# Attention with the values by token: two pairs projected at once, passed through DRAM, and the keys mixed in quarters

## The chip, the cores and the metric

The kernel runs on one core of a Trainium2 chip. Its time is the device time of one execution in microseconds (us). Of the kernel before there are three timed runs, with a median of 3061.31 us (3059.88 to 3065.31), and one profiled execution.

## What is computed

A language model's tower on 4096 tokens with width 256, in three stages: a transformer of six layers, one attention layer (the one changed here), and a mixture of experts. The attention layer works on 2 sequences of 2048 tokens with 16 heads of width 64. Cut to what matters:

```python
h = h + attn(layernorm(h))                     # 2 sequences x 2048 tokens x 256
q, k, v = x @ w_q, *split(x @ w_kv)            # 16 heads of 64
# heads 0 to 3: each bucket of 32 tokens looks at its neighbours too
dots = einsum('bnie,bnje->bnij', q_buckets, look_around(k_buckets))   # 32 x 96
local_out = softmax(dots) @ look_around(v_buckets)
# heads 4 to 15: each bucket also sees one mixed from all 64 buckets
feats = concat([q_buckets.sum(2), k_buckets.sum(2)])     # 64 buckets x 128
R = softmax(relu(feats @ sort_w))                        # 64 x 64
bk_r, bv_r = R @ k_buckets, R @ v_buckets                # mixed keys and values
dots2 = q_buckets @ concat([bk_r, k_buckets]).T * 64 ** -0.5          # 32 x 64
sink_out = softmax(dots2) @ concat([bv_r, v_buckets])
out = concat([local_out, sink_out]) @ w_out + b_out
```

## The kernel before

The five compute engines are TensorE (PE), VectorE (DVE), ScalarE (ACT), GpSimd (POOL) and SyncE (SP, which here only issues transfers). Each has its own instruction list in the function `attention`, and they wait for one another by semaphores.

A unit of work is a pair of heads, so that two heads of 64 fill 128 partitions. A sequence has 8 pairs: 2 with the look-around (called local: 12 value blocks, softmax in 4 units) and 6 with the mixed buckets (called sort: softmax in 2 units). The helper `pairs` (L764) runs `start(b)` for each sequence and then `body(i, n, local, then)` for each of its pairs, in hardware loops; `then` names the next pair, whose projection is put into this pair's body to cover its softmax. So the order of the work is written by hand, engine by engine.

`start(b)` does the layer norm: VectorE copies x into a buffer (L1160), TensorE transposes it to token-major (L973), VectorE takes the statistics, ScalarE normalises (L871), TensorE transposes back (L988), and the result is split into a high and a low part, y_hi (ScalarE, L877) and y_lo (VectorE, L1165). Every large product is fp32 made of three matmuls on such parts (`passes`, L1001).

For a pair, `project` (L1006) makes queries, keys and values, channels in the partitions: 12 blocks of 512 tokens with 6 matmuls each, 72 in all. GpSimd splits the weights (L826 to L834) and, for a sort pair, copies the values with the tokens in another order (v_by_t, L849). `turn` (L1018) transposes 128x128 tiles so that tokens or buckets stand in the partitions: 64 transposes for a sort pair. The bucket sums are two VectorE reductions (L1273), the logits two small products. Their softmax goes to r_two, and TensorE transposes it into r_diag. The mixing (L1097) is 64 fp32 matmuls of 128 columns: two of its four units make mixed keys, two mixed values, with k_bk and v_bk stationary. VectorE (L1221) and ScalarE (L920) each copy half of every unit out of PSUM. The mixed values are then transposed once more. The scores (L1061), the softmax (VectorE L1242 to L1260, ScalarE L934) and the attention product (L1124) follow, then the output projection (L1139 on) with three passes, whose result VectorE adds to x (L1287).

PSUM has two tensors of four banks: `ring` for projections, transposes and the output, `quad` for scores, mixing and the attention product.

## Time and profile before

| | before |
|---|---|
| median of 3 runs | 3061.31 us |
| profiled execution, its span | 3062.67 us, 3060.9 us |
| granted TensorE clock, mean over the span | 0.96 |
| PE busy | 2831.1 us, 92% |
| DVE busy | 1995.7 us, 65% |
| ACT busy | 1548.1 us, 51% |
| POOL busy | 659.5 us, 22% |

The attention stage lies between 1355.3 and 2346.5 us of the span, from its first copy of x (L1160) to its last addition to x (L1287). Busy times say how long an engine worked; the wait that ends last in a stage says what bounds it. The stages before and after are untouched.

### The profile page before, as it was taken

How to read it: one execution, taken by the hardware profiler on the slowest of the kernel's cores; microseconds unless marked ns; L12 is line 12 of the kernel's file. 1: busy time of each engine (PE TensorE's matmuls, PEld its weight loads, DVE VectorE, ACT ScalarE, POOL GpSimd, SP SyncE). 2: the span in 40 equal slices, each digit the busy share in tenths (PEclk: the TensorE clock that was granted, in tenths of full speed). 3: DMA queues.
4: the chain of work that ended last, by engine and by line, in shares of the span. 5: the costliest groups of instructions: out<-in, count | busy, mean ns of one | idle time of the engine just before them, and what ended most of it. 6: DMA issues, size and time to landing. Idle time of an engine off the chain costs nothing. (4 is left out here: it accounts for less than half of the span.)

```text
span 3060.9 us, 56814 instructions
## 1 busy us (share of the span) xinstructions
PE 2831.1 (92%) x21302; PEld 2463.7 (80%) x21302; DVE 1995.7 (65%) x3190; ACT 1548.1 (51%) x2565; POOL 659.5 (22%) x526
## 2 busy tenths in 40 slices
PE   5999999999999999968999977899996999999997
PEld 4788888888888888856788766787885888899997
DVE  3577777777777777775767664876676434455452
ACT  1556655555665555645455544455543423355542
POOL 4111111111111111130201100111012144135443
PEclk8999999999999999978999998999997799999998
DMA  7100000000000000000000000000001212133331
GB/s 166 56 11 10 11 10 11 10 10 8 10 10 10 10 10 10 7 14 1 17 9 8 15 8 9 9 9 15 8 8 49 66 37 40 41 98 94 92 91 25
DMA packets 55482, 86.87 MB, mean 28 GB/s; under 512 B 8839, under 2 KB 35310, under 8 KB 55368
## 3 DMA queue, kind: packets, MB, share of 16 engines
q1 hardware_dynamic: 32816, 62.31, 6.4%
q0 software_dynamic: 16560, 16.89, 3.8%
q10 hardware_dynamic: 5992, 6.12, 0.6%
q8 instruction: 76, 1.25, 0.2%
q14 instruction: 38, 0.31, 0.0%
HBM read 62.30 MB, written 28.27 MB: 30 GB/s over the span
## 5 line engine op out<-in xcount | busy, mean ns | idle before, releaser
L309 ACT ACTIVATE t_h<-t_ps_h,t_b 128x512 f32<-128x512 f32 x384 | 266.0, 693 | 475.0 <-issue 392.0
L584 DVE TENSOR_TENSOR t_h_lo<-t_h,t_h_hi 128x512 fp32r<-128x512 f32 x384 | 264.7, 689 | 138.5 <-ACT t_h_hi L310 137.4
L423 PE MATMUL t_ps_h<-t_a_hi,t_w_hi 128*128 128x512 f32 x768 | 313.9, 409 | 12.3 <-ACT t_h_hi L310 10.5
L424 PE MATMUL t_ps_h<-t_a_hi,t_w_lo 128*128 128x512 f32 x768 | 301.4, 392 | 0.0
L436 PE MATMUL t_ps_y<-t_h_hi,t_w_hi 128*128 128x512 f32 x768 | 300.8, 392 | 0.0
L437 PE MATMUL t_ps_y<-t_h_hi,t_w_lo 128*128 128x512 f32 x768 | 299.6, 390 | 0.0
L310 ACT ACTIVATE t_h_hi<-t_ps_h,t_b 128x512 fp32r<-128x512 f32 x384 | 264.3, 688 | 0.0
L1694 PE MATMUL e_ps<-e_f_hi,e_w_hi 128*128 (+2 forms) x704 | 251.6, 357 | 0.0
L1695 PE MATMUL e_ps<-e_f_lo,e_w_hi 128*128 (+2 forms) x704 | 249.0, 354 | 0.0
L1696 PE MATMUL e_ps<-e_f_hi,e_w_lo 128*128 (+2 forms) x704 | 249.0, 354 | 0.0
L428 PE MATMUL t_ps_h<-t_a_lo,t_w_hi 128*128 128x512 f32 x768 | 237.4, 390 | 0.0
L440 PE MATMUL t_ps_y<-t_h_lo,t_w_hi 128*128 128x512 f32 x768 | 237.0, 390 | 0.0
L423 PEld LDWEIGHTS t_ps_h<-t_a_hi,t_w_hi 128*128 128x128 f32 x768 | 144.9, 189 | 55.9 <-ACT t_h_hi L310 32.6
L1260 DVE STREAM_TRANSPOSE a_p_diag<-a_scratch 32x1024 f32<-32x1024 f32 (+1 forms) x160 | 180.8, 1130 | 8.8 <-PE a_quad L1124 5.9
L1002 PE MATMUL a_ring<-a_y_hi,a_w_hi 128*128 128x512 f32 x384 | 162.0, 422 | 26.1 <-ACT a_q_t L888 11.9
L428 PEld LDWEIGHTS t_ps_h<-t_a_lo,t_w_hi 128*128 128x128 f32 x768 | 144.4, 188 | 32.5
L440 PEld LDWEIGHTS t_ps_y<-t_h_lo,t_w_hi 128*128 128x128 f32 x768 | 144.4, 188 | 31.1
L436 PEld LDWEIGHTS t_ps_y<-t_h_hi,t_w_hi 128*128 128x128 f32 x768 | 144.4, 188 | 31.1
L437 PEld LDWEIGHTS t_ps_y<-t_h_hi,t_w_lo 128*128 128x128 f32 x768 | 144.5, 188 | 30.7
L1124 PE MATMUL a_quad<-a_p_diag,a_v_tok 128*64 128x128 f32 x2048 | 140.4, 282 | 30.9 <-DVE a_p_diag L1260 30.9
L1124 PEld LDWEIGHTS a_quad<-a_p_diag,a_v_tok 128*64 128x64 f32 x2048 | 132.2, 141 | 43.6 <-issue 43.6
L1936 DVE TENSOR_TENSOR e_g_lo<-e_g,e_g_hi 128x512 fp32r<-128x512 f32 (+1 forms) x120 | 103.6, 863 | 94.7 <-ACT e_g_hi L1642 94.7
(273 smaller groups left out, 6918.3 us busy)
## 6 DMA issues: line engine op xcount, KB each, us to landing
e_w_stage<-in_we SPq DMA_DIRECT2D x64, 384.0 KB, 3.1
t_w_stage<-in_wf SPq DMA_DIRECT2D x56, 256.0 KB, 2.6
a_w_stage<-in_wa SPq DMA_DIRECT2D x17, 512.0 KB, 3.5
rows_for<-t_fill ACTq DMA_DIRECT2D x5, 910.0 KB
e_xr<-rows_for SPq DMA_DIRECT2D x7, 650.0 KB
out<-e_ht SPq DMA_DIRECT2D x8, 512.0 KB, 3.2
out<-e_yo POOLq DMA_DIRECT2D x8, 512.0 KB
t_a<-in_wqo SPq DMA_DIRECT2D x6, 512.0 KB, 5.6
```

The source lines that it names most:

```text
L309: act.activation(h32[:, m % 2, :], ps_h[:, m % 2, :], ACT.Relu, bias=b1[:, l, m:m + 1])
L310: act.activation(h_hi[:, m, :], ps_h[:, m % 2, :], ACT.Relu, bias=b1[:, l, m:m + 1]).then_inc(h_hi_ready, 1)
L423: pe.matmul(ps_h[:, m % 2, :], w1(w_hi, par, kc, m), a_hi[:, b, kc, :], start=(kc == 0), stop=False)
L424: pe.matmul(ps_h[:, m % 2, :], w1(w_lo, par, kc, m), a_hi[:, b, kc, :], start=False, stop=False)
L428: mm = pe.matmul(ps_h[:, m % 2, :], w1(w_hi, par, kc, m), a_lo[:, b, kc, :], start=False, stop=(kc == DC - 1))
L436: pe.matmul(ps_y[:, oc, :], w2(w_hi, par, k, oc), h_hi[:, k, :], start=(k == 0), stop=False)
L437: pe.matmul(ps_y[:, oc, :], w2(w_lo, par, k, oc), h_hi[:, k, :], start=False, stop=False)
L440: mm = pe.matmul(ps_y[:, oc, :], w2(w_hi, par, k, oc), h_lo[:, k, :], start=False, stop=(k == FC - 1))
L584: dve.tensor_tensor(h_lo[:, m, :], h32[:, m % 2, :], h_hi[:, m, :].bitcast(F32), ALU.subtract).then_inc(h_lo_ready, 1)
L1124: mm = pe.matmul(quad[r * DH:(r + 1) * DH, tile // GT, (tile % GT) * P:(tile % GT + 1) * P], values[local][w][:, tile, r * DH:(r + 1) * DH ...
L1694: pe.matmul(out, lhs[0], rhs[0], start=start, stop=False, skip_group_check=check)
L1695: pe.matmul(out, lhs[0], rhs[1], start=False, stop=False, skip_group_check=check)
```

## The change

The attention function is written anew as straight-line code, one list per engine, without hardware loops. What it does, for a sort pair unless another is named:

- Queries and keys are still projected pair by pair, 48 matmuls. The values are projected by token, for two pairs at once (`project_values`, in the step of every odd pair and ahead of pairs 0 and 8): 128 tokens of y are stationary and the weights of two pairs, 256 columns, move; 96 matmuls of 256 columns for two pairs. Every block holds tokens 16 apart (partition p has tokens 16p to 16p+15), so y_hi, y_lo and q_t are written with a stride.
- These values go to DRAM in one piece per pair (`write_own`), 8 KB per partition, and come back by tiles of 128 tokens in pieces of 512 bytes: 1 MB for a sort pair (`read_values`), 3 MB for a local pair, whose neighbours are read with a shift of 32 tokens (`shifted_values`). These reads wait until the attention product of the pair before is done. The mixed values go through DRAM too (`write_mixed`, `read_mixed`, 1 MB each).
- All transposes but the 16 of the keys go, and so does GpSimd's copy v_by_t.
- The bucket sums are four fp32 matmuls of the weights with y summed by bucket (y_sum, made once per sequence by VectorE in the layer norm).
- The keys are mixed by 64 matmuls of 64x64 over 64 columns, all four banks of `quad` at once; only VectorE reads them (`read_mixed_keys`, behind the softmax of both units). The values are mixed by 4 fp32 matmuls of 512 columns, bank by bank, each when VectorE has read that bank's keys; ScalarE reads them.
- The copy of x ahead of the layer norm goes, and the output of pair i-1 is projected behind the first two units of scores of pair i.

The core of the diff:

```diff
+    v_mixed = k_bk
+    own_rows = nc.dram_tensor("a_own_rows", (2, SEQ + 2 * BK, P), F32, kind="Internal").ap()
+    mixed_rows = nc.dram_tensor("a_mixed_rows", (SEQ, P), F32, kind="Internal").ap()
...
+        def shifted_values(i):
+            for dest, at, which in ((v_by_tile[0], 0, 0), (k_bk, BK, 0), (v_by_tile[1], 2 * BK, 1)):
+                by_tile = own_rows[i % 2, at:at + SEQ].rearrange("(t p) c -> p t c", p=P)
+                for half in (slice(0, ST // 2), slice(ST // 2, ST)):
+                    sp.dma_start(dest[:, half], by_tile[:, half]).then_inc(v_moved[which], 16)
...
+            for ab in range(2):
+                sp.dma_start(own_rows[ab, BK:BK + SEQ].rearrange("(p m) c -> p m c", m=ST), v_two[:, ab]).then_inc(v_written, 16)
+        def write_mixed(n):
+            sp.wait_ge(mix_read, n * 4 + 4)
+            sp.dma_start(mixed_rows.rearrange("(p m) c -> p m c", m=ST), v_mixed[:]).then_inc(mixed_written, 16)
+        def read_values(i):
+            by_tile = own_rows[i % 2, BK:BK + SEQ].rearrange("(t p) c -> p t c", p=P)
+            for half in (slice(0, ST // 2), slice(ST // 2, ST)):
+                sp.dma_start(v_by_tile[0][:, half], by_tile[:, half]).then_inc(v_moved[0], 16)
+        def read_mixed(i):
+            sp.wait_ge(mixed_written, (sort_number(i) + 1) * 16)
+            by_tile = mixed_rows.rearrange("(t p) c -> p t c", p=P)
+            for half in (slice(0, ST // 2), slice(ST // 2, ST)):
+                sp.dma_start(v_by_tile[1][:, half], by_tile[:, half]).then_inc(v_moved[1], 16)
...
+        sp.wait_ge(v_read, 8)
+        write_own()
+        sp.wait_ge(v_written, written_by(0))
+        sp.wait_ge(fwd_done, SG)
+        shifted_values(0)
...
+                    sp.dma_start(sort_w[:], io["sort_w"][(n + 1) % SORT_PAIRS]).then_inc(sort_loaded, 16)
+            if with_values(i):
+                sp.wait_ge(v_read, (nxt // 2) * 8 + 8)
+                if nxt + 2 < N:
+                    sp.wait_ge(wv_ready, nxt // 2 + 1)
+                    sp.dma_start(wv_stage[:], io["wv"][(nxt // 2 + 1) % (PAIRS // 2)]).then_inc(wv_loaded, 16)
+                for w in range(2):
+                    sp.wait_ge(v_moved[w], moved_by(i, w))
+                write_own()
+            if mixes(nxt):
+                sp.wait_ge(v_moved[1], moved_by(i, 1))
+                write_mixed(sort_number(nxt))
+            sp.wait_ge(pv_done, units_before(nxt))
+            sp.wait_ge(v_written, written_by(nxt // 2))
+            if mixes(nxt):
+                read_values(nxt)
+                read_mixed(nxt)
+            else:
+                if nxt % PAIRS == 0:
+                    sp.wait_ge(fwd_done, nxt // PAIRS * SG + SG)
+                shifted_values(nxt)
...
-                act.activation(y_hi[:, :, g * G:(g + 1) * G], quad[:, (g % 2) * 2:(g % 2) * 2 + 2, :], ACT.Copy).then_inc(y_hi_ready, 1)
...
+                    ins = act.activation(q_t[:].rearrange("p (q m) -> p m q", m=ST)[:, 4 * g:4 * g + 4, :],
+                                         src.rearrange("p (m q) -> p m q", m=4), ACT.Copy)
...
+        def read_mixed(n):
+            act.wait_ge(r_turned, n + 1)
+            act.activation(r_t[:], quad[:, 3, 2 * P:3 * P], ACT.Copy).then_inc(r_ready, 1)
+            for h in range(2):
+                ins = act.activation(r_wide[:, :, :, h], quad[:, 3, 3 * P:4 * P].rearrange("p (r u) -> p r u", r=2), ACT.Copy, scale=halves[:, h:h + 1])
+            ins.then_inc(r_ready, 1)
+            for at in range(4):
+                act.wait_ge(mix_done, n * 8 + (at + 5))
+                r, first = at // 2, (at % 2) * 8
+                act.activation(v_mixed[:, first:first + 8, r * DH:(r + 1) * DH], quad[:, at, :].rearrange("p (m c) -> p m c", c=DH), ACT.Copy).then_inc(mix_read, 1)
...
+            if mixes(nxt):
+                read_sums(n)
+                read_projection(nxt, 0)
+                exponent(i, 1)
+                read_logits(n)
+                read_projection(nxt, 1)
+                sorting_exponent(n)
+                read_turned(nxt)
+                if with_values(i):
+                    read_values(nxt // 2)
+                read_mixed(n)
...
+        def project_values(d):
...
+                for k in range(2):
+                    m = 2 * j + k
+                    for kc in range(DC):
+                        ys = [y[:, kc, m * P:(m + 1) * P] for y in (y_hi, y_lo)]
+                        mm = passes(ring[:, j % 4, k * D:(k + 1) * D], ys, (wv_hi[:, kc, :], wv_lo[:, kc, :]), kc == 0, kc == DC - 1)
+                mm.then_inc(v_done, 1)
...
+            for kind in range(2):
+                for kc in range(DC):
+                    mm = pe.matmul(quad[:, 3, kind * NB:(kind + 1) * NB], w_stage[:, kind, kc * P:(kc + 1) * P], y_sum[:, kc, :],
+                                   start=(kc == 0), stop=(kc == DC - 1))
+            mm.then_inc(sums_done, 1)
...
+            for k in range(2):
+                tr = pe.transpose(quad[:, 3, (2 + k) * P:(3 + k) * P], r_two[:, k, :], ident[:])
+            tr.then_inc(r_turned, 1)
+            pe.wait_ge(turned_read, n * 4 + 4)
+            for half in range(2):
+                pe.wait_ge(r_ready, n * 2 + half + 1)
+                for m in range(8):
+                    for h in range(2):
+                        for r in range(2):
+                            rows = slice(h * NB, (h + 1) * NB)
+                            mm = pe.matmul(quad[r * DH:(r + 1) * DH, half * 2 + h, m * NB:(m + 1) * NB],
+                                           k_bk[rows, half * 8 + m, r * DH:(r + 1) * DH], r_t[rows, r * NB:(r + 1) * NB], start=True, stop=True)
+                mm.then_inc(mix_done, 2)
+            pe.wait_ge(v_read, (i // 2) * 8 + 8)
+            for r in range(2):
+                for half in range(2):
+                    pe.wait_ge(keys_mixed, n * 4 + (r * 2 + half + 1))
+                    mm = pe.matmul(quad[:, r * 2 + half, :].rearrange("p (m c) -> p m c", c=DH), r_wide[:, r].rearrange("p u h -> p (u h)"),
+                                   v_two[:, i % 2, half * 8:half * 8 + 8, r * DH:(r + 1) * DH], start=True, stop=True)
+                    mm.then_inc(mix_done, 1)
...
+                out(i - 1)
+            if local:
+                scores(i, 2)
+                scores(i, 3)
+                project(nxt, 0)
+                attend(i, (0,))
+                project(nxt, 1)
+                attend(i, (1,))
+                if with_values(i):
+                    project_values(nxt // 2)
+                attend(i, (2, 3))
+                if mixes(nxt):
+                    bucket_sums(nxt)
...
+                turn(nxt)
+                if with_values(i):
+                    project_values(nxt // 2)
+                mix(nxt)
+            elif nxt < N:
+                normalise(nxt // PAIRS)
+                project_values(nxt // 2)
+                project(nxt, 0)
+                project(nxt, 1)
+            attend(i, (0, 1))
+        out(N - 1)
...
+        for i in range(N):
+            nxt, local = i + 1, is_local(i)
+            less_maximum(i, 0)
+            if i:
+                add_out(i - 1, 0, 8)
+            less_maximum(i, 1)
+            if nxt < N and nxt % PAIRS == 0:
+                normalise(nxt // PAIRS)
+            probabilities(i, 0)
+            if mixes(nxt) and not local:
+                sorting(sort_number(nxt))
+            probabilities(i, 1)
+            if local:
+                for u in (2, 3):
+                    less_maximum(i, u)
...
+            if mixes(nxt) and not local:
+                read_mixed_keys(sort_number(nxt))
+            low_attended(i)
+            if mixes(nxt) and local:
```

TensorE at the mixing of a sort pair, before: four units of mixing, then the mixed values are transposed (v_bk holds the values by bucket, a_scratch the mixed ones), then the scores.

```order
L1082 MATMUL a_ring<-a_ident,a_r_two 128x128
L44 ISA
L1097 MATMUL a_quad<-a_r_diag,a_k_bk 64x128 x32
L44 ISA
L1097 MATMUL a_quad<-a_r_diag,a_v_bk 64x128 x16
L44 REGISTER_ALU
L1097 MATMUL a_quad<-a_r_diag,a_v_bk 64x128 x16
L1101 REGISTER_ALU
L1029 MATMUL a_ring<-a_ident,a_scratch 128x128 x4
```

The same place after (v_two holds the values of two pairs by token):

```order
L1209 MATMUL a_ring<-a_ident,a_keys 128x128 x16
L1227 MATMUL a_quad<-a_ident,a_r_two 128x128 x2
L1236 MATMUL a_quad<-a_r_t,a_k_bk 64x64 x64
L1243 MATMUL a_quad<-a_v_two,a_r_wide 128x512 x4
L1294 MATMUL a_quad<-a_p_diag,a_v_by_tile 64x128 x64
L1273 MATMUL a_quad<-a_keys,a_q_t 32x64 x128
```

The mixing of the next pair now stands ahead of the attention product (L1294) of the current one, which waits behind it in TensorE's list.

VectorE at the same place, before: the softmax of the sorting matrix (r_two), four copies of mixed keys and values, then the softmax of the scores.

```order
L1217 TENSOR_SCALAR a_r_two<-a_r_log,a_r_small 128x64 x2
L1220 ISA
L1221 COPY a_keys<-a_quad 128x512
L1220 REGISTER_ALU
L1221 COPY a_keys<-a_quad 128x512
L1220 REGISTER_ALU
L1221 COPY a_scratch<-a_quad 128x8x64
L1220 REGISTER_ALU
L1221 COPY a_scratch<-a_quad 128x8x64
L1235 REGISTER_ALU
L1242 TENSOR_REDUCE a_s_small<-a_scratch 128x16
```

And after:

```order
L1449 STREAM_TRANSPOSE a_p_diag<-a_scratch 32x32x32 x4
L1455 TENSOR_REDUCE a_r_small<-a_r_log 128x1
L1457 TENSOR_SCALAR a_r_small<-a_r_small 128x1
L1459 RECIPROCAL a_r_small<-a_r_small 128x1
L1461 TENSOR_SCALAR a_r_two<-a_r_log,a_r_small 128x128
L1462 TENSOR_SCALAR a_r_two<-a_r_log,a_r_small 128x128
L1439 TENSOR_REDUCE a_s_small<-a_scratch 128x16
L1441 RECIPROCAL a_s_small<-a_s_small 128x16
L1443 TENSOR_TENSOR a_scratch<-a_scratch,a_s_small 128x1024
L1449 STREAM_TRANSPOSE a_p_diag<-a_scratch 32x32x32 x4
L1469 COPY a_keys<-a_quad 128x8x64 x4
L1476 TENSOR_TENSOR a_att_lo<-a_quad,a_att_hi 128x512 x4
```

The copies of the mixed keys (L1469) now stand behind the whole second unit of the softmax (L1439 to L1449).

## Rows read from the trace of the kernel before

**Rows 1.** Windows: us, then busy us and instructions of each engine, clock, DMA share, GB/s
```profile
1522.50:1577.90 55.40, 51.45 (x686) 44.59 (x683) 37.96 (x41) 28.91 (x46) 7.57 (x5) 1.00 0.04 12
1355.30:1386.70 31.40, 13.90 (x65) 12.23 (x65) 22.91 (x62) 13.38 (x25) 13.62 (x13) 0.55 0.10 34
1386.70:1408.30 21.60, 20.91 (x88) 16.93 (x88) 0.55 (x2) 10.31 (x15) 2.23 (x2) 0.88 0.00 1
2294.00:2346.50 52.50, 35.12 (x593) 32.01 (x589) 32.49 (x41) 18.13 (x30) 4.20 (x6) 0.87 0.03 12
```

**Rows 2.** Timeline of GpSimd (start, us, idle before): output projections of pairs 6 and 9 done
```profile
1799.24 0.40 POOL L832 CAST a_wo_hi<-a_w_stage 128x256 fp32r<-128x256 f32 x1 [6.80 <-PE a_ring L1004]
2017.44 0.40 POOL L832 CAST a_wo_hi<-a_w_stage 128x256 fp32r<-128x256 f32 x1 [8.69 <-PE a_ring L1004]
```

**Rows 3.** Timeline of TensorE in one sort pair
```profile
2159.02 0.39 PE L1004 MATMUL a_ring<-a_y_hi,a_w_lo 128*128 128x512 f32 x1
2160.38 0.39 PE L1004 MATMUL a_ring<-a_y_hi,a_w_lo 128*128 128x512 f32 x1
2186.10 1.99 PE L1029 MATMUL a_ring<-a_ident,a_v_by_t 128*128 128x128 f32 x16
2189.96 3.71 PE L1097 MATMUL a_quad<-a_r_diag,a_k_bk 128*64 128x128 f32 x64 [1.71 <-ACT a_r_diag L916]
2200.20 5.69 PE L1061 MATMUL a_quad<-a_keys,a_q_t 64*32 64x64 f32 x256
2217.93 3.74 PE L1124 MATMUL a_quad<-a_p_diag,a_v_tok 128*64 128x128 f32 x64 [0.47 <-DVE a_p_diag L1260]
```

**Rows 4.** Timeline of TensorE in the experts: matmuls of 256 columns, eight apart
```profile
2703.15 0.28 PE L1744 MATMUL e_ps<-e_w_hi,e_g_hi 128*128 128x256 f32 x1
2704.09 0.28 PE L1744 MATMUL e_ps<-e_w_hi,e_g_hi 128*128 128x256 f32 x1
```

**Rows 5.** An fp32 matmul of the tower by its line (ns, least/median/most; two records each)
```profile
L372 PE MATMUL t_ps_h<-t_a x48: 379/380/634, 14.5 to 47.9; 128*128 128x256 f32 x48
```

**Rows 6.** Timeline of VectorE in one sort pair
```profile
2191.97 0.69 DVE L1221 COPY a_keys<-a_quad 128x512 f32<-128x512 f32 x1 [4.92 <-PE a_quad L1097]
2207.61 1.21 DVE L1242 TENSOR_REDUCE a_s_small<-a_scratch 128x16 f32<-128x1024 f32 x1
2210.00 1.21 DVE L1250 TENSOR_REDUCE a_s_small<-a_scratch 128x16 f32<-128x1024 f32 x1
2217.81 1.22 DVE L1250 TENSOR_REDUCE a_s_small<-a_scratch 128x16 f32<-128x1024 f32 x1
2225.63 2.29 DVE L1273 TENSOR_REDUCE a_sums<-a_q_t 128x64 f32<-128x2048 f32 x1
2234.58 4.87 DVE L1287 TENSOR_TENSOR x<-a_ring,x 128x512 f32 x8
```

**Rows 7.** Timeline of ScalarE in the same pair
```profile
2193.71 0.60 ACT L920 ACTIVATE a_keys<-a_quad 128x512 f32<-128x512 f32 x1 [1.15 <-PE a_quad L1097]
2195.46 1.07 ACT L920 ACTIVATE a_scratch<-a_quad 128x512 f32<-128x512 f32 x1 [1.15 <-PE a_quad L1097]
2203.26 1.71 ACT L928 ACTIVATE a_scratch<-a_quad 128x1024 f32<-128x1024 f32 x1 [1.35 <-PE a_quad L1061]
```

**Rows 8.** DMA queues (packets, MB, share of 16 engines' span), and issues of SP
```profile
q1 hardware_dynamic: 32816, 62.31, 6.4%
q0 software_dynamic: 16560, 16.89, 3.8%
q10 hardware_dynamic: 5992, 6.12, 0.6%
...
t_w_stage<-in_wf SPq DMA_DIRECT2D x56, 256.0 KB, 2.6
a_w_stage<-in_wa SPq DMA_DIRECT2D x17, 512.0 KB, 3.5
```

**Rows 9.** Windows across a pause of TensorE in the first local pair
```profile
1434.00:1436.00 2.00, 0.27 (x1) 0.27 (x2) 1.86 (x4) 1.65 (x3) 0.00 (x0) 1.00 0.00 0
1436.00:1438.00 2.00, 2.00 (x7) 1.53 (x7) 1.93 (x4) 1.87 (x4) 0.00 (x0) 0.58 0.00 0
```

More of the change, by code:

```diff
@@ L790, in _ @@
         sp.dma_start(w_stage[:], io["wa"][0]).then_inc(w_loaded, 16)
[L792 to L804 removed]
+        sp.dma_start(wv_stage[:], io["wv"][0]).then_inc(wv_loaded, 16)
@@ L855, in _, with normalise @@
-        pairs(pool, start, body)
+        pool.memset(v_by_tile[0][:, 0, :], 0.0).then_inc(pads_ready, 1)
+        split_weights(1)
+        split_value_weights(1)
+        for i in range(1, N):
+            if i + 1 < N:
+                split_weights(i + 1)
+            split_out_weights(i)
+            if i % 2 == 0 and i + 2 < N:
+                split_value_weights(i // 2 + 1)
     @block.scalar
     def _(act):
-        def start(b):
+        def normalise(b):
             def root(g):
@@ L958, in _, with read_values, read_sums @@
-        pairs(act, start, body)
+        def read_values(d):
+            for j in range(8):
+                act.wait_ge(v_done, d * 8 + (j + 1))
+                if j == 0 and d:
+                    act.wait_ge(v_written, written_by(d - 1))
+                act.activation(v_two[:, :, 2 * j:2 * j + 2, :], ring[:, j % 4, :].rearrange("p (m a c) -> p a m c", m=2, a=2), ACT.Copy).then_inc(v_read, 1)
+        def read_sums(n):
+            act.wait_ge(sums_done, n + 1)
+            act.activation(sums[:], quad[:, 3, 0:2 * NB].rearrange("p (k u) -> p k u", k=2), ACT.Copy).then_inc(sums_read, 1)
@@ new lines, in turn, with logits @@
+        def turn(i):
+            n = sort_number(i)
+            pe.wait_ge(proj_read, i * 8 + 8)
+            for c in range(4):
+                if with_values(i - 1) and is_local(i - 1):
+                    pe.wait_ge(v_read, i // 2 * 8 + (c + 5))
+                for k in range(4):
+                    t = 4 * c + k
+                    tr = pe.transpose(ring[:, c, k * P:(k + 1) * P], own_keys[:, t * P:(t + 1) * P], ident[:])
+                tr.then_inc(turned, 1)
+        def logits(i):
+            n = sort_number(i)
+            pe.wait_ge(sums_read, n + 1)
@@ new lines, in logits, with mix @@
+                pe.matmul(quad[h, 3 - r, 2 * NB:3 * NB], sums[h, 1, :], sort_w[h, 1, :], start=False, stop=True).then_inc(logits_done, 1)
+        def mix(i):
+            n = sort_number(i)
+            pe.wait_ge(r_two_done, n + 1)
+            for k in range(2):
[12 more added lines that the diff above has]
+            pe.wait_ge(v_read, (i // 2) * 8 + 8)
+            for r in range(2):
+                for half in range(2):
[3 more added lines that the diff above has]
+                    mm.then_inc(mix_done, 1)
@@ new lines, in attend @@
+            v = [v_by_tile[0], k_bk, v_by_tile[1]] if local else v_by_tile
+            for w in range(2):
+                pe.wait_ge(v_moved[w], moved_by(i, w))
+            for u in units:
+                k = units_before(i) + u
+                pe.wait_ge(s_read, units_before(i) + min(u + 3, U) if local else units_before(i + 1))
+                if mixes(i + 1) and not local:
+                    pe.wait_ge(mix_read, sort_number(i + 1) * 4 + 2 + 2 * u)
+                elif u == 0 and not local and i + 1 < N:
+                    pe.wait_ge(y_summed, (i + 1) // PAIRS * SG + SG)
+                pe.wait_ge(p_ready, k + 1)
@@ L1145, in body @@
                        (att_hi[:, cols], att_lo[:, cols]), True, True).then_inc(out_done, 1)
-            if then and not then[1]:
-                logits(i, then[0])
-        pairs(pe, start, body)
+        normalise(0)
+        project_values(0)
+        project(0, 0)
+        project(0, 1)
+        for i in range(N):
+            nxt, local = i + 1, is_local(i)
+            scores(i, 0)
+            scores(i, 1)
+            if i:
+                out(i - 1)
[9 more added lines that the diff above has]
+                attend(i, (2, 3))
+                if mixes(nxt):
+                    bucket_sums(nxt)
+                    turn(nxt)
+                    logits(nxt)
+                    mix(nxt)
+                continue
+            if mixes(nxt):
+                bucket_sums(nxt)
+                project(nxt, 0)
+                logits(nxt)
+                project(nxt, 1)
+                turn(nxt)
+                if with_values(i):
+                    project_values(nxt // 2)
+                mix(nxt)
+            elif nxt < N:
+                normalise(nxt // PAIRS)
+                project_values(nxt // 2)
+                project(nxt, 0)
+                project(nxt, 1)
+            attend(i, (0, 1))
```

729 lines of the change are left out of this document (362 added, 367 removed).

## The prediction

> **What bounds the kernel now.** The page's shares first: TensorE is busy 92% of the span, and the attention stage, the only one touched, takes 991.2 us of it (1355.3 to 2346.5). Then windows by stage [rows 1]. Five sort pairs follow each other from 1522.5, where GpSimd is released by the first of their output projections, to 1799.24 [rows 1, 2], so a sort pair takes 276.7/5 = 55.4 us. In one of them TensorE is busy 51.45 us, VectorE 37.96, ScalarE 28.91, at clock 1.00. TensorE is the bound, so a pair gets shorter by what leaves TensorE, until VectorE's chain becomes the longer. The other 437 us are edges: layer norm with its first projection (31.4 + 21.6 us, clocks 0.55 and 0.88), local pairs, a last pair without cover (52.5 us, TensorE busy 35.12 of it).
>
> **What a sort pair costs TensorE, before and after.** Six projection matmuls of 512 columns take 1.36 us (starts 2159.02 and 2160.38, [rows 3]), 0.227 each. Before, in us: projection 72 x 0.227 = 16.4; turns 64 x 0.118 = 7.5 (1.99 for 16 with the last one's tail); mixing 2 x 3.71 less tails = 7.2; scores 5.7; attention product 2 x 3.7 = 7.4; output 24 x 0.227 = 5.5; logits and r_two 0.6. Sum 50.3, near the 51.45 busy.
>
> After:
> - Queries and keys 48 x 0.227 = 10.9. Values: 96 matmuls of 256 columns at (2704.09 - 2703.15)/8 = 0.118 [rows 4] = 11.35 for two pairs, all in the odd steps. That is 5.65 a pair for 5.45 before: no gain.
> - Turns 1.9 for 7.5.
> - Key mixing: 64 matmuls of 64x64 tiles over 64 columns, two records each. Nearest is the scores' row, 256 records in 5.69, 22 ns each [rows 3]: 128 x 22 ns = 2.8. If only two tiles of the array overlap as in the old mixing (3.71 us for 64 records of 128 columns, 58 ns; half the columns, 29 ns), 3.6; if four overlap, 1.8.
> - Value mixing: an fp32 record of 256 columns lasts 379 ns [rows 5], what an fp32r matmul of 512 columns lasts (0.39, [rows 3]), so it takes 2 cycles a column and spaces 0.21; 4 matmuls x 2 records x 512 columns = 3.4 us. Together 6.2 for 7.2.
> - Bucket sums 4 fp32 matmuls, some 1.0 with their fp32 weight loads. They take 2.29 us and a second, slower reduction from VectorE [rows 6].
>
> Sum after: 10.9 + 5.65 + 1.9 + 6.2 + 1.0 + 0.7 + 5.7 + 7.4 + 5.5 = 44.9. TensorE alone would give 10.5 us a pair, but the order and VectorE's chain take some back.
>
> **A sort step on the new lists.** T is the start of the scores of pair i. The scores of unit 0 take 2.9, ScalarE's read of them 1.71 [rows 7]: VectorE starts at 4.8. Subtracting the maximum takes 2.4 (2207.61 to 2210.00, [rows 6]), adding the output 4.9, the second maximum 2.6 with a hand-over: 15.0. A unit of probabilities takes 7.8 (2210.00 to 2217.81, and again to 2225.63): 22.8. Then the sorting matrix, with a wait for ScalarE's exponential behind its reads of the keys: 25.8. Second unit 33.6. Then the four key copies of 0.69: 34.3, 35.0, 35.7, 36.4.
>
> *Even i (no value projection):* TensorE has scores 5.7, output 5.5, sums, queries, logits, keys, turn, r_two and key mixing, over at 29.9. It then waits: the first value matmul needs the first bank of keys read, at 34.4. That is the wait that the change adds, and behind it in TensorE's list stand the four value matmuls and the whole attention product of pair i, whose probabilities were ready at 33.6. Values to 37.8, attention product to 45.3. A pause of 4.5 us costs more than itself: after one of some 2 to 3 us the granted clock goes from 1.00 to 0.58 while TensorE works again [rows 9], near its lower level of 1.2 GHz of 2.4. The 21.6 us after a cold start average 0.88 [rows 1], which is 5.2 us at half speed, 2.6 lost. So 48.
>
> *Odd i:* the values fill the pause. TensorE: turn over at 26.8, values 38.2, r_two 39.2, keys 42.0, value mixing (keys' copies keep pace) 45.4, attention 52.9. TensorE-bound.
>
> Steps 2 to 6 are three even and two odd: 3 x 48 + 2 x 52.9 = 249.8 for 276.7, so -26.9; in the second sequence (2017.44 to 2294.00, 276.6) -26.8. ScalarE reads values and mixed values beside this, GpSimd only splits weights: no end.
>
> **Transfers.** A queue-10 packet of 1.02 KB takes 0.6% x 16 x 3060.9 us / 5992 = 49 ns, one of queue 0, of the same size, 112 ns, one of queue 1 of 1.9 KB 95 ns [rows 8]. The new reads are pieces of 512 bytes, for which there is no row: I take 49 ns, the nearest row's packet unshortened; by bytes it would be 25, and queue 0's 112 is the far end. 1 MB has 128 pieces for each of 16 engines: 6.3 us, and a fixed 1.7 (512 KB land in 3.5, 256 KB in 2.6: 1.8 per 512 KB). 3 MB then 20.5; the contiguous write of 2 MB 4 x 1.8 + 1.7 = 8.9. In a sort step the reads start with T, behind the mixed write of 5.3, and end near T + 20, before 34: hidden even at 112 ns. In local pairs they aren't.
>
> The Trainium skill, DMA: Bandwidth & Descriptors, in Specifications, says that transfers reach line rate from 512 B. By that rule the pieces go by bytes; queues 1 and 10, where 1.9 and 1.02 KB cost in proportion, agree above 1 KB, and no row tests 512 bytes.
>
> **The edges, from the stage's start (1355.3).**
> - Layer norm and values. The strided y_hi and y_lo cost more (ScalarE 1.07 for 0.60 where it writes strided, [rows 7]; eight such halves on each of two engines), y_sum adds some 1.2 a group, the copy of x goes: 31.4 + 7 = 38.4. Values 11.35 + 2.6 cold = 52.4, queries and keys 63.3. SP writes the values only when the eight projection blocks are done, though they were ready at 52.4: 63.4 + 8.9 = 72.3, the read of 3 MB to 92.8. TensorE could begin the attention product of pair 0 at about 79: a wait of 14 us.
> - Pair 0 then needs 11.2 (12 blocks, 1.5 x 7.4), keys 5.45, 1 of hand-overs, 2.6 cold: 113.1. Its buffers are free only then: 3 MB for pair 1 until 133.7, of which its scores, an output and queries cover all but 1. Pair 1 with 11.35 of values: 161.5. Then, uncovered, sums, turn, logits, softmax, key mixing, copies and value mixing in series, 16: pair 2 starts at 177.5, and the output of pair 1 is done at 188.8, against 167.2 (1522.5 - 1355.3) before: **+21.6**.
> - From the output of pair 6 (438.6) on: layer norm 38.4 with no attention work beside it, values 14, queries and keys 10.9, attention product 8.7 (to 510.6), the reads of pair 8 behind it to 531.2 (TensorE ready at 530.2), then as above without the cold part: pair 10 starts at 613.3, the output of pair 9 ends at 624.6. 186.0 for 218.2 (1799.24 to 2017.44): **-32.2**, since two turns, a copy and the hardware loop's hand-overs go.
> - The last pair: pair 15 starts at 863.1, pair 14's output is done at 874.4, then softmax, attention product and output of pair 15, 33.2, to 907.6. Before, 52.5, since its mixing stood there: **-19.3**.
>
> Sum: +21.6 - 26.9 - 32.2 - 26.8 - 19.3 = -83.6. 3062.7 - 83.6 = 2979.1 for the profiled execution; this lies 1.4 above the median, so **2978**.
>
> **Rivals.**
> 1. *Transfers by bytes and no lost clock.* 25 ns a piece make 3 MB 11.3 us: the first wait shrinks by 9.2, the three others by 1. If the clock holds in the six even steps, 15.6 less; four tiles in key mixing, 1.0 less in the four odd steps and two serial places: 6. Each alone 2966, 2962, 2972, all together 2944. For it: packets on two queues in proportion to bytes [rows 8]. Against it: TensorE's 4.5 us pause is longer than the one in [rows 9]. The Trainium skill's TensorEngine Tiling (Array Packing), in The Solution, has 64x64 as four independent tiles; the scores' 22 ns, already on small tiles, doesn't reach half of the old mixing's 29, so the row bears it out in part only.
> 2. *The hand-overs cost 3 us more a step.* A step passes through ScalarE some fifteen times in a fixed order, and one late read moves all that follow; before, 4 of 55.4 us were idle with a looser order. Ten steps x 3: 3008.
> 3. *Slower: dear pieces.* At 112 ns, 3 MB take 44.7, 24.2 more at each of the local pairs 0, 1, 8 and 9, where nothing covers it: +97, 3075. It decides from 103 ns on (83.6/4 = 20.9 more for each 3 MB). For it: 1.02 KB packets at that price exist; against it: they belong to GpSimd's queue 0, which no new read uses.
> 4. *The change does nothing to the bound* (VectorE's 38 us a pair and its waits end the steps at 55 after all): 3060. Against it: VectorE loses at least 4.6 us of sums a pair (2 x 2.29) and all its waits in a step are counted above.
>
> **Chances.** Forecast 0.40, rival 1 0.27, rival 2 0.22, rival 3 0.08, rival 4 0.03. The range, 2935 to 3025, takes in the first three. A measurement tells 0.2% (6 us) from no change: faster 0.89, same 0.02, slower 0.09.
>
> **What would show it.** Right: sort steps of about 48 and 53 us in turn; in the even ones TensorE idle 4 to 5 us ahead of the first value matmul, released by VectorE's key copy, and a clock under 1 behind it; TensorE waiting some 14 us for v_by_tile in pair 0 and about 1 us in pairs 1, 8 and 9; layer norms of 38 us; some 50 ns a packet on SP's queue. Wrong: even steps as long as odd ones, waits for v_by_tile in sort pairs (then the mixed values' way through DRAM isn't hidden), or 3 MB reads far from 20 us, which sets the local pairs.

## The result, and the profile after

The changed kernel takes 3030.26 us (median of 4 runs, 3028.56 to 3031.78) beside 3063.27 us for the kernel before in the same comparison: a ratio of 0.9893, 95% interval 0.9876 to 0.9910. That is 33 us, where 83.6 had been forecast. The time lies outside the stated range (2935 to 3025): the direction was right, the size was not. The profiled execution took 3030.66 us, its span is 3028.9.

TensorE's share of busy time hardly moves (92% before, 91% now; page, part 1; us busy, share, instructions), so the share says nothing about where the gain went:

```profile
PE 2756.9 (91%) x21122; PEld 2382.4 (79%) x21122; DVE 1950.8 (64%) x3164; ACT 1451.2 (48%) x2396; POOL 613.7 (20%) x524
```

TensorE's busy time fell by 74 us (2831.1 to 2756.9), the time by 33: some 40 us of it came back as waiting. The changed kernel's waits of TensorE in the attention stage, cut to those that matter below (total us, times, longest; "issue" is time in which it waits for nothing that the profile shows):

```profile
PE a_quad L1137 <- ACT a_k_bk L975: 37.5, 8, 7.6
PE a_quad L1243 <- DVE a_keys L1469: 27.9, 6, 5.1
PE a_quad L1294 <- DVE a_p_diag L1449: 25.2, 6, 11.0
PE a_quad L1273 <- issue: 17.3, 8, 4.7
PE a_quad L1294 <- DMA a_v_by_tile<-a_own_rows: 7.9, 1, 7.9
PE a_quad L1294 <- ACT a_scratch L1042: 7.5, 3, 2.6
PE a_ring L1147 <- issue: 3.5, 1, 3.5
```

The first line belongs to the two layer norms. The second is the wait that the prediction named: 6 times, 5.1 us at most, forecast at 4.5. The lines with "issue" weren't foreseen. With smaller ones (1.6, 0.4 and 0.2) they make 23 us; the kernel before had 0.2 us in the whole stage.

The stage cut at the starts of TensorE's scores (1544.24, 1806.07, 1888.14, 2010.10, 2273.43; rows of L1273), us, with the last column for the second experiment below. The first row is counted from 1355.3 in all three; the stage's first instruction stands at 1356.4 in the changed kernel and at 1354.8 in the experiment, so 1.6 us of the difference in that row lie ahead of the stage.

| stretch | forecast | after | reads issued later |
|---|---|---|---|
| stage start to pair 2 | 177.5 | 188.9 | 186.8 |
| pairs 2 to 7, five sort steps | 249.8 | 261.8 | 249.8 |
| pair 7 to pair 8, with the layer norm | 83.3 | 82.1 | 77.2 |
| pairs 8 to 10, two local pairs | 102.7 | 122.0 | 119.4 |
| pairs 10 to 15, five sort steps | 249.8 | 263.3 | 251.0 |
| pair 15 to the end | 44.5 | 41.6 | 41.3 |

The 52 us missing are 25.5 in sort steps, 28.0 in the four local pairs and 2.7 ahead of pair 0 (its scores start 66.0 us into the stage for 63.3), less 4 elsewhere. An even sort step, pair 4, on TensorE (start, us, idle before in brackets):

```profile
1650.23 2.94 PE L1273 MATMUL a_quad<-a_keys,a_q_t 64*32 64x64 f32 x128
1653.38 1.21 PE L1273 MATMUL a_quad<-a_keys,a_q_t 64*32 64x64 f32 x44 [0.20 <-DVE a_att_lo L1476]
1656.41 2.25 PE L1273 MATMUL a_quad<-a_keys,a_q_t 64*32 64x64 f32 x84 [1.82 <-issue]
...
1681.41 2.09 PE L1236 MATMUL a_quad<-a_r_t,a_k_bk 64*64 64x64 f32 x128 [0.89 <-ACT a_r_t L1027]
1688.59 6.55 PE L1243 MATMUL a_quad<-a_v_two,a_r_wide 128*128 128x512 f32 x8 [5.09 <-DVE a_keys L1469]
...
1702.26 2.10 PE L1273 MATMUL a_quad<-a_keys,a_q_t 64*32 64x64 f32 x90
```

and VectorE in the same step:

```profile
1682.74 4.99 DVE L1449 STREAM_TRANSPOSE a_p_diag<-a_scratch 32x1024 f32<-32x1024 f32 x4
1687.76 2.48 DVE L1469 COPY a_keys<-a_quad 128x512 f32<-128x512 f32 x4
```

The scores, 5.69 us in one piece before [rows 3], are cut in two by 1.82 us in which TensorE waits for nothing but its own instructions. The output projection and VectorE's chain start later by that and by a lower clock behind it. The key copies begin 37.5 us into the step (1687.76 - 1650.23), 3.9 later than forecast; with the reads moved (second experiment) they begin at 34.8, so 2.7 of the 3.9 go with the pause. The value mixing behind them runs 6.55 us, at half the clock (window: us, then busy us and records of PE, PEld, DVE, ACT, POOL, granted clock, DMA share, GB/s):

```profile
1688.59:1695.14 6.55, 6.55 (x10) 2.56 (x12) 1.65 (x3) 1.79 (x3) 0.00 (x0) 0.56 0.00 0
```

In an odd step, without the wait, it takes 3.67. The step is 52.0 us, not 48.

### The profile page after: what moved, and what is told of

Read it like the earlier page. It is cut to its first block and busy times, and to the rows that moved or that the text cites. A ratio compares the mean times of both kernels' runs of the same rounds, so it can differ in the third digit from the quotient of the medians.

```text
span 3028.9 us, 54572 instructions
## 1 busy us (share of the span) xinstructions
PE 2756.9 (91%) x21122; PEld 2382.4 (79%) x21122; DVE 1950.8 (64%) x3164; ACT 1451.2 (48%) x2396; POOL 613.7 (20%) x524
## 5 line engine op out<-in xcount | busy, mean ns | idle before, releaser
L423 PEld LDWEIGHTS t_ps_h<-t_a_hi,t_w_hi 128*128 128x128 f32 x768 | 144.9, 189 | 56.1 <-ACT t_h_hi L310 32.7
L1294 PE MATMUL a_quad<-a_p_diag,a_v_by_tile 128*64 128x128 f32 x2048 | 148.2, 286 | 40.6 <-DVE a_p_diag L1449 25.2
L1449 DVE STREAM_TRANSPOSE a_p_diag<-a_scratch 32x1024 f32<-32x1024 f32 (+1 forms) x160 | 180.8, 1130 | 3.0
L1294 PEld LDWEIGHTS a_quad<-a_p_diag,a_v_by_tile 128*64 128x64 f32 x2048 | 137.5, 144 | 53.5 <-issue 53.2
L424 PEld LDWEIGHTS t_ps_h<-t_a_hi,t_w_lo 128*128 128x128 f32 x768 | 145.1, 189 | 23.6
```

The lines of the kernel that those rows point to most:

```text
L423: pe.matmul(ps_h[:, m % 2, :], w1(w_hi, par, kc, m), a_hi[:, b, kc, :], start=(kc == 0), stop=False)
L424: pe.matmul(ps_h[:, m % 2, :], w1(w_lo, par, kc, m), a_hi[:, b, kc, :], start=False, stop=False)
L1294: mm = pe.matmul(quad[r * DH:(r + 1) * DH, tile // GT, (tile % GT) * P:(tile % GT + 1) * P], v[w][:, tile, r * DH:(r + 1) * DH], p_diag[:, ...
```

## Experiments

Each kernel ran beside the kernel before on the same chip. "After" is 3030.26 us. The kernel before took 3061.9 to 3063.8 us in these comparisons, so differences of a microsecond or two between kernels of different comparisons say nothing.

**Is it the reads from DRAM that delay TensorE's instructions?** Two theories: A, the instructions come through the transfer engines and are late beside bulk reads; B, straight-line code without hardware loops is enough.

*First, nearly no reads.*

```diff
-  sp.dma_start(v_by_tile[0][:, half], by_tile[:, half])
+  sp.dma_start(v_by_tile[0][:, half.start:half.start + 1], by_tile[:, half.start:half.start + 1])
```

(and alike for the other reads; GpSimd clears the two tiles of values at the start, since most of them is no longer written)

> The changed kernel with every read of values from DRAM cut to an eighth (one tile of eight in each transfer), so that the values used are wrong; all waits, the writes to DRAM and all computation stay. Two theories on TensorE's 23 us of idle time put down to issue in the attention stage (0.2 us in the kernel before). Theory A: TensorE's own instructions come through the same transfer engines, and while 2 to 3 MB are being read they arrive late, where they are short (scores, 22 ns each). Then this kernel has under 5 us of such idle time, the scores of the sort pairs take 5.9 instead of 8.4 us; with the 7.9 us wait of pair 0 for its values gone too, 2990 to 3005 us for 3030. Theory B: the straight-line code alone, without hardware loops, causes it. Then the 23 us stay and only pair 0 gains: 3018 to 3022 us.

Measured: 3005.69 us (ratio 0.9811, 0.9796 to 0.9826). Issue waits in the stage, in total, times, longest:

```profile
PE a_quad L1274 <- issue: 2.6, 1, 2.6
PE a_quad L1237 <- issue: 1.6, 1, 1.6
PE a_ring L1148 <- issue: 0.4, 1, 0.4
```

4.6 us are left of 23. For theory A, against B alone. The time is just over the range. Pair 0 is 4.1 us shorter (46.7 for 50.8), and the ten sort steps take 504.6 us for 525.1.

*Second, the same reads at another moment.*

```diff
             if mixes(nxt):
+                sp.wait_ge(out_done, nxt * 8)
                 read_values(nxt)
                 read_mixed(nxt)
```

> The changed kernel, with the reads for a sort pair issued only when the output projection of the pair before is done, so beside the long projection matmuls instead of beside the scores. Theory A (instruction fetch is late beside bulk reads where TensorE's instructions are short): issue waits in scores and output projection of sort pairs go, about 15 us over the stage; even steps lose some 2 us each, the odd ones about 1; 3010 to 3020 us. The reads end near 31 us into the step, before the attention product at 37, so nothing new waits for them. Theory B (straight-line code alone): the waits stay where they are, 3030.

Measured: 3001.52 us (ratio 0.9800, 0.9786 to 0.9813), 28.7 us less than after; theory A had said 10 to 20. All reads are there, but those of the sort pairs now run beside matmuls of 512 columns. The scores of pair 4 are whole again (2.94 + 3.28 us), and its step is 49.4 us, from 1642.35 to 1691.76:

```profile
1642.35 2.94 PE L1274 MATMUL a_quad<-a_keys,a_q_t 64*32 64x64 f32 x128
1645.52 3.28 PE L1274 MATMUL a_quad<-a_keys,a_q_t 64*32 64x64 f32 x128 [0.23 <-DVE a_att_lo L1477]
...
1691.76 2.96 PE L1274 MATMUL a_quad<-a_keys,a_q_t 64*32 64x64 f32 x128
```

The last column of the table above shows where the gain lies (the two profiled executions are 34.0 us apart, the medians 28.7): five sort steps take 249.8 us, what the prediction had worked out, and the other five 251.0. So the sort steps' arithmetic held, and 24.3 of the 25.5 us that they missed were the late instructions. Expected was only the length of the issue waits; in pair 2 one of 3.5 us goes and the step is 4.9 shorter, since each also moves VectorE's chain in the even steps and the layer norm's start.

The trace shows the mechanism itself. The instructions come as packets of 16 KB on a queue of their own, number 8. Each of the 12 issue waits of the changed kernel ends 1.3 to 1.6 us after such a packet has landed (1.2 to 1.7 us in the kernel before and in six of the experiments). (The queue's name doesn't tell the engine; that the packets are TensorE's is read from this agreement.) The packet itself takes much the same time, 1.2 us beside the reads and 1.1 without in pair 6; it starts late. In pair 6 it starts 5.3 us into the step in the changed kernel and 2.3 us in with the reads moved, for an issue wait of 2.4 us. The queues in the first 5.2 us of that step (packets, MB, share of 16 engines), first after, with no instruction packet:

```profile
q1 hardware_dynamic: 2070, 1.05, 74.2%
```

then with the reads moved, with nothing else:

```profile
q8 instruction: 1, 0.02, 1.4%
```

*Third, pieces or bytes?* The same reads in pieces of 4 KB, so of wrong tokens:

```diff
-  mixed_rows.rearrange("(t p) c -> p t c", p=P)
+  mixed_rows.rearrange("(p t) c -> p t c", p=P)
```

> The changed kernel with every read of values from DRAM in pieces of 4 KB (eight rows that lie together) instead of 512 bytes: the same bytes at the same moments, an eighth of the pieces, and so the values of wrong tokens. It tells what in the reads makes TensorE's instructions late. If it is the number of pieces queued ahead of the fetch: the issue waits (23 us) go and the even steps are 48 us, about 3003. If it is the bytes on the engines: the reads take about as long (3 MB in 12 us, or 8 to 9 us at 350 to 430 GB/s), and most of the issue waits stay, 12 us or more: 3015 to 3030.

Measured: 3031.62 us (ratio 0.9910, 0.9892 to 0.9928), with 18.8 us of issue waits in the scores and 4.9 in smaller lines. The engines move 383 GB/s in the reads of pair 0 (1434 to 1440 us) for 299 before, yet the waits stay: it isn't the number of pieces. What is left is the bytes, or the time that they keep the engines busy; the runs don't tell these two apart.

*Fourth, the kernel before with a load.* 2 MB of unused copies beside its scores:

```diff
                 sp.dma_start(sort_w[:], io["sort_w"][n % SORT_PAIRS])
+                sp.wait_ge(mix_read[0], n * 4 + 4)
+                for k in range(4):
+                    sp.dma_start(load_rows[k].rearrange("(t p) c -> p t c", p=P), io["wa"][k]...)
```

> The kernel before with a load added: in every sort pair SP copies 2 MB within DRAM in pieces of 512 bytes from the end of the mixing on, beside the last transposes and the scores; nothing uses the copy. The kernel before had 0.2 us of issue waits in the attention stage. Theory A (instructions arrive late beside bulk traffic, where they are short, looped code or not): 12 pairs get waits of 1 to 4 us in scores or the projection behind, 15 to 40 us more than the kernel before: 3078 to 3103. Theory B (it takes straight-line code): under 2 us of waits, within 5 us of the kernel before.

Measured: 3151.38 us (ratio 1.0293, 1.0276 to 1.0311), but for another reason, as its waits say:

```profile
PE a_ring L1008 <- POOL a_w_lo L834: 63.7, 10, 7.0
...
PE a_quad L1067 <- issue: 10.4, 4, 3.3
```

The load stood ahead of the pair's weight load in SP's list, so the weights came late. As a test of A against B it failed; but its four issue waits stood only in each loop's first pair and in the pair behind each loop. That gave a third theory, F: traffic delays only instructions that are fetched, and a loop's body is fetched once. *Fifth*, the load behind the weight load:

```diff
             sp.dma_start(w_stage[:], io["wa"][(i + 1) % PAIRS])
+            if not local:
+                ...  # the same copies
```

> The kernel before with the same 2 MB of unused copies a sort pair as in the run before it, but issued behind the pair's weight load instead of ahead of it; there the weights came late and TensorE waited 63.7 us for them, which hid what was asked. Its issue waits in the scores stood only in the first pair of each hardware loop (3.3 and 2.2 us) and in the pair behind each loop (2.6 and 2.2 us), none in the other eight. Theory F: bulk traffic delays only instructions that are fetched, and a loop's body is fetched once; then four waits of 2 to 4 us remain and the time is 8 to 15 us over the kernel before, 3070 to 3078. Theory A without that limit: all 12 pairs wait, 3085 to 3100. Theory B: no waits, 3063.

Measured: 3069.01 us (10 runs; ratio 1.0027, 1.0017 to 1.0036). Its issue waits in the stage:

```profile
PE a_quad L1068 <- issue: 9.2, 4, 2.6
```

They end at 1542.5, 1822.8, 2038.7 and 2318.8: the first pair of each loop and the pair behind it. In the loop's second pair the same load is issued at 1591.90, and the scores run through beside it (first the first pair's scores behind their wait, then the second pair's, then the window of the latter, with 311 GB/s):

```profile
1542.49 2.26 PE L1068 MATMUL a_quad<-a_keys,a_q_t 64*32 64x64 f32 x83 [1.70 <-issue]
...
1593.76 5.64 PE L1068 MATMUL a_quad<-a_keys,a_q_t 64*32 64x64 f32 x256
...
1593.76:1599.40 5.64, 5.64 (x258) 5.34 (x257) 1.00 (x1) 3.04 (x3) 0.00 (x0) 1.00 1.08 311
```

The instruction queue says why (packets, MB, share, from 1560 to 1800 us, where sort pairs follow each other). First this kernel, inside a hardware loop:

```profile
q8 instruction: 1, 0.02, 0.0%
```

then the changed kernel, straight-line:

```profile
q8 instruction: 23, 0.38, 0.7%
```

Theory F is borne out at all 12 pairs: traffic delays only what is fetched, and the loop's later turns fetch nothing. Each of the two alone costs little here: straight-line code with an eighth of the reads had 4.6 us of issue waits, and bulk traffic beside the eight later turns none. The time was a microsecond under F's range; the excess over the kernel before, 7.1 us, is no more than its 9.2 us of waits.

**What are VectorE's key copies worth?**

```diff
+            for at in range(4):
+                act.wait_ge(mix_done, n * 8 + (at + 1))
+                act.activation(mixed_keys..., quad[:, at, :]..., ACT.Copy).then_inc(keys_mixed, 1)
-                read_mixed_keys(sort_number(nxt))   # VectorE
```

> The changed kernel with the mixed keys read out of PSUM by ScalarE instead of VectorE, so not behind the softmax of unit 1. Theory D: in even sort steps the value mixing waits 5.1 us for VectorE's key copies and then runs at half clock (5.2 to 6.5 us for 3.7 when warm). Reading at once puts value mixing and unit 0 of the attention product ahead of the end of VectorE's softmax (37.5 us into the step), and the step ends at 37.5 + 3.7 + a hand-over, about 45 for 52: 6 even steps x 6 to 7 = 36 to 42 us, 2988 to 2995. Rival: the step is set by VectorE's softmax and by ScalarE, which gets four more copies; then the attention product waits for the probabilities instead, and the step loses under 3 us: 3013 to 3030.

Measured: 2992.89 us (ratio 0.9772, 0.9758 to 0.9785), 37.4 us less. Pair 4's mixing and attention product now follow without a gap:

```profile
1676.30 3.70 PE L1248 MATMUL a_quad<-a_v_two,a_r_wide 128*128 128x512 f32 x8
1679.93 7.26 PE L1299 MATMUL a_quad<-a_p_diag,a_v_by_tile 128*64 128x128 f32 x128
```

The value mixing is back at 3.70 us. Even steps take 42 to 47 us for 47 to 54, with the late instructions still in them. So the last part of the change, reading the mixed keys by VectorE behind the softmax, costs 37 us. The prediction had priced it about so, at 4.5 us of wait and 2.6 of lower clock in six even steps, 42.6 in all, but had taken it as given with the change. Odd steps took 53.2 to 56.1 us, about as before the edit.

**What sets a local pair?** The prediction had added up TensorE's work. Theory C: VectorE's softmax chain. Three kernels; in the first ScalarE's order changes:

```diff
-                read_projection(nxt, 1)
                 exponent(i, 2)
                 exponent(i, 3)
+                read_projection(nxt, 1)
```

> The changed kernel; in local pairs ScalarE takes the exponentials of units 2 and 3 ahead of its reads of the projected keys instead of behind them. Theory C: in local pairs VectorE's softmax chain sets the time, not TensorE's sum, and it stood idle 7.2 us in pair 0 and 2.7 in pairs 1, 8, 9 behind these reads. Then 5 to 12 us less: 3018 to 3025. Rival: TensorE and the reads of the values set a local pair, VectorE's idle time is slack; 3030 (within 2).

Measured: 3025.70 us (ratio 0.9871, 0.9856 to 0.9887). Pair 0 lasts 44.2 us (1421.1 to 1465.3) for 50.8, pair 8 49.4 for 51.4. The median fell by 4.6 us, just under the 5 to 12 that theory C had said, and the two intervals overlap: the profile shows the mechanism in pair 0, the time alone doesn't settle it.

In the second, the first values are written early:

```diff
-        sp.wait_ge(proj_done, 8)
-        sp.dma_start(w_stage[:], io["wa"][1]).then_inc(w_loaded, 16)
         ...
         sp.wait_ge(v_read, 8)
         write_own()
+        sp.dma_start(w_stage[:], io["wa"][1]).then_inc(w_loaded, 16)
```

> The changed kernel; the first pair's values are written to DRAM as soon as they are projected, not behind the projections of queries and keys, and the next weights are loaded behind that write. Theory E: the 7.9 us that TensorE waits for the values of pair 0 come from this order alone (3 MB arrive in some 12 us). Then the write starts 11 us sooner, the wait goes, with the lower clock behind it: 8 to 11 us less, 3019 to 3022. Rival: the local pair is set by VectorE's softmax chain, whose units 2 and 3 follow at 6 us each whatever the first product does: 3 us or less, 3027 to 3030.

Measured: 3027.39 us (ratio 0.9880, 0.9862 to 0.9897). The wait for the values is gone, and others stand in its place in pair 0:

```profile
1438.32 0.40 PE L1293 MATMUL a_quad<-a_p_diag,a_v_by_tile 128*64 128x128 f32 x2 [2.86 <-ACT a_scratch L1041]
1454.75 0.66 PE L1293 MATMUL a_quad<-a_p_diag,a_v_by_tile 128*64 128x128 f32 x2 [4.64 <-DVE a_p_diag L1448]
```

Pair 0 is 6.6 us shorter all the same (44.2 for 50.8). But the median fell by 2.9 us only, which is within what runs differ by and the rival's size: in the profiled execution the second sequence's sort steps took 266.9 us for 263.3.

In the third, VectorE takes the second maximum ahead of the output additions in local pairs:

```diff
             less_maximum(i, 0)
+            if local:
+                less_maximum(i, 1)
             if i:
                 add_out(i - 1, 0, 8)
-            less_maximum(i, 1)
+            if not local:
+                less_maximum(i, 1)
```

> The changed kernel; in local pairs VectorE subtracts the maximum of unit 1 ahead of adding the previous pair's output instead of behind it. Theory C (a local pair lasts as long as VectorE's chain): in pairs 1, 8 and 9 adding the output took 8.3 us for 4.9 us of work, since it waits for TensorE there; unit 1 fills that wait, 2 to 3 us less a pair, 6 to 9 in all: 3021 to 3024. Rival (TensorE's work and the transfers set a local pair): 3030, or later, since the output projection then waits for its banks.

Measured: 3030.12 us (ratio 0.9892, 0.9875 to 0.9908): nothing in the median, against theory C as it was put. Pairs 1, 8 and 9 lasted 2.2, 1.3 and 0.5 us less by the score starts, in an execution that at 3026.15 was the fastest of the four. The changed kernel's trace has VectorE as the last releaser of the attention product only in pairs 0 and 8; in 1 and 9 the value projection (11.8 us) fills those places, and TensorE's own sum stands. Theory C fits two of the four pairs, pair 0 by experiment and pair 8 by its waits and by 2.0 us of the first edit.

**Do the gains add?** Later reads, exponentials first, keys by ScalarE and the early write together:

```diff
+  (the four edits above, unchanged)
```

> The changed kernel with four edits together: reads for sort pairs behind the output projection, exponentials of units 2 and 3 ahead of the key reads in local pairs, mixed keys read by ScalarE, first values written early. If the four mechanisms are apart: measured -29, -5 and -37 for three of them, and up to -9 for the fourth: 2950. Rival: late instruction fetch and VectorE's key copies cost the same time (what starts late in an even step is waited for behind the softmax anyway), so the gains overlap, -50 in all: 2980.

Measured: 2953.57 us (ratio 0.9632, 0.9617 to 0.9648). 28.7 + 37.4 + 4.6 + 2.9 = 73.6, measured 76.7: they add, so the late instructions and the key copies are separate costs. Its even sort steps take 40.7 to 43.9 us, shorter than the odd ones (52.2 to 52.5). Last, ScalarE reads the keys only in steps without value projection:

```diff
-                read_mixed(n)
+                read_mixed(n, with_values(i))
```

> As the kernel with four edits, but ScalarE reads the mixed keys only in steps without value projection, VectorE in the others and in local pairs. With ScalarE everywhere the odd steps took 53.3 to 56.2 us for 53.0 to 55.9 before. If ScalarE's four extra copies delay these steps: 1 us less in each of 4, some 4 us under the kernel with four edits. Rival: the odd steps are set by TensorE and by late instructions alone: the same time within 2 us.

Measured: 2951.36 us (ratio 0.9626, 0.9611 to 0.9640). The medians are 2.2 us apart and the intervals overlap, so the rival's "within 2 us" is nearer than the 4 us of the other side. Either of the two beats both kernels: 3.7% under the kernel before.

## Why the prediction was wrong, point by point

1. *The bound and TensorE's sum for a sort pair.* Right. The odd steps were to take 52.9 us and took 53.0 and 53.4 in the first sequence, 54.0 and 56.1 in the second; with the reads moved all four take 52.2 to 52.4, and ten steps 500.8 us for 499.6.
2. *The added wait in even steps*, VectorE's key copies behind its softmax: right in place (L1243, six times), 5.1 us for 4.5. The lower clock behind it: 6.55 - 3.67 = 2.9 us for 2.6 in pair 4, and 1.5 to 2.9 over the six.
3. *The even step of 48 us.* The failing step. It took 53.0, 52.0 and 50.5 us in the first sequence and 54.1, 51.6 and 47.5 in the second, since "scores 5.7, output 5.5" took no account of the instructions themselves: the sort steps missed 25.5 us in all, 20.8 of it in the even ones. The sentence "In a sort step the reads start with T [...]: hidden even at 112 ns" asked only when the reads end, not what they disturb.
4. *Local pairs.* The second failing step, 28.0 us. "11.2 (12 blocks, 1.5 x 7.4), keys 5.45, 1 of hand-overs" was a sum over TensorE. From its first attention product, pair 8 took 27.3 us (1912.29 to 1939.56) for 17.7. Of that 6.3 are waits for probabilities (4.64 and 1.66): VectorE needs 6.2 us a unit (rows of L1439, 1924.09 and 1930.26), and it had stood idle 2.66 us behind ScalarE's key reads:

```profile
1924.09 0.95 DVE L1439 TENSOR_REDUCE a_s_small<-a_scratch 128x8 f32<-128x768 f32 x1 [2.66 <-ACT a_scratch L1050]
...
1930.26 0.95 DVE L1439 TENSOR_REDUCE a_s_small<-a_scratch 128x8 f32<-128x768 f32 x1
```

   The rest is the lower clock behind the waits: units of 4.7 and 4.5 us beside others of 3.1. That product began 24.2 us into pair 8 for 20.6, and not for want of values: its releaser is ScalarE's read of scores (L1042, 2.62 us). Pairs 1 and 9 begin it 3 us late for the same reason (23.7 and 23.6 for 20.6), and spend 3 more from there on (30.8 for 27.8), 1.6 of it in a first unit of 4.75 us instead of 3.11, behind a wait of 2.3 to 2.6 us. In pair 0 two errors met: the product began 6.3 us earlier than forecast (23.2 us into the pair for 29.5), TensorE waiting 7.9 us for its values instead of 14, and took 7.3 longer (27.6 for 20.3). That its 50.8 us are near the forecast's 49.8 was luck.
5. *Transfers.* Mis-sized, in rival 1's direction. Six reads of 512 KB were issued from 1431.18 and their first user ran at 1444.49: 13.3 us for 3 MB, where 20.5 were taken and 11.3 by bytes. The queue in that window (packets, MB, share of 16 engines):

```profile
q1 hardware_dynamic: 6476, 3.46, 103.9%
```

   1.039 x 16 x 13.3 / 6476 = 34 ns a packet, for 49 taken and 25 by bytes. That is 15 GB/s an engine where queue 10's 1.02 KB had 21 [rows 8]. The Trainium skill's DMA: Bandwidth & Descriptors, Specifications, has line rate from 512 B on. The trace comes nearer to that rule than to the value that the forecast took, but doesn't reach it: 299 GB/s with pieces of 512 bytes and 383 with pieces of 4 KB, in the same place of the two kernels. The forecast gave these reads 7 us too many at four places; that shortened nothing in pairs 1, 8 and 9, since other waits stood right behind (point 4).
6. *Key mixing.* 128 records in 2.09 us, 16 ns each, for 2.8 forecast and 1.8 as the bound of four tiles: the lower bound was nearly met, which takes 0.7 from the forecast's sum of 44.9 us.
7. *Layer norm, last pair.* From pair 7 to 8 82.1 us for 83.3, the end 41.6 for 44.5: right to 3 us in number. But 82.1 contains a late instruction (2.3 us of waiting in pair 7's scores), and without it the stretch takes 77.2. The forecast was 6 us too long there and an unforeseen cost of 5 hid it: luck again.
8. *The rivals.* Rival 2 (3 us more a step) gave 3008 and comes nearest in time, 2.6 us a step, but its cause was hand-overs through ScalarE, and that isn't what the steps show. Late instructions stood in no rival: the kernel before has 0.2 us of such waits, in looped code with little traffic, and the change takes away both conditions.

What stays open: why the instruction packets start late beside reads, some 1.4 us of the 3 that pairs 1 and 9 took too long from their first attention product on, and the 2 to 4 us by which the exponentials and the early write changed the median less than their pair.

## What to carry to other kernels

When a change unrolls loops and adds bulk transfers, look for the place where the bulk transfers lie beside many short instructions, and move them beside long ones; one wait moved the time by 29 us here. A copy that releases TensorE shouldn't stand behind a block of 8 us on its engine if another engine is free. And in a stretch where the units of a softmax pass through three engines in turn, follow the chain from unit to unit: the sum over the busiest engine is only a lower bound.

## What the runs showed of the hardware that wasn't expected

- TensorE's instructions are fetched by the same engines that carry the data, 16 KB at a time, and all its 12 issue waits end 1.3 to 1.6 us after such a packet landed. Beside 2 MB of reads at about 290 GB/s it stood still for 0.2 to 4.7 us in or behind stretches of short matmuls (22 ns a record, two records each); with the same reads beside 512-column matmuls two such waits were left in the stage (2.0 us in pair 10, beside the write of mixed values, and 1.3 us in the key mixing of pair 12's step with no transfer beside it, so not all of them need one).
- A hardware loop's body of a whole pair isn't fetched again: 1 instruction packet in 240 us, for 23 in straight-line code, and none of the eight later turns of the two loops waited under the same traffic.
- Packets of 4 KB instead of 512 bytes raised the rate of the reads (383 GB/s for 299) but changed neither the waits (23.7 us for 23) nor the time.
- After waits of 3.2 to 5.1 us the four value matmuls ran 5.2 to 6.6 us instead of 3.67, at a granted clock of 0.56 in pair 4; clock 1.00 where ScalarE read the keys and no wait stood ahead.
